# Two conditioned linear-attention layers on 8 cores: q tiles, weight roundings and one masked v tile reordered in the engines' queues

### Which function is being tuned?

```python
xn = layernorm(x) * norm_scale + norm_bias
q, k, v = xn @ Wq + bq, xn @ Wk + bk, xn @ Wv + bv   # k and v masked
q = softmax(q over the columns of a head);  k = softmax(k over the rows)
attn = einsum('bhse,bhsd->bhed', k, v)
y = einsum('bhtd,bhed->bhte', q, attn)
scale, shift = split(silu(emb) @ film_emb_W + film_emb_b)   # emb: 1024
h = layernorm(y) * (1 + scale) + shift
x = x + silu(h) @ film_out_W + film_out_b
```

### What does the change do?

On VectorE, in both layers, q tiles 0 and 1 are taken before film chunks 6 and 7 respectively, instead of after both. On ScalarE, in both layers, v tile 3 is masked before the output weights are rounded; and in layer 0 the four roundings of layer 1's v weights no longer stand ahead of all q tiles, but two behind the copy of q tile 0 and two behind the copy of q tile 1. On GpSimd, the low part of gated tile 1 waits until y tile 2 is normalised.

```diff
@@ VectorE, each layer
                 sum_attention(layer)
-                weight_film(layer, range(EMB_CHUNKS - 2, EMB_CHUNKS))
+                take_q(layer, 0)
                 add_film(layer)
-                take_q(layer, 0)
+                weight_film(layer, (EMB_CHUNKS - 2,))
                 take_q(layer, 1)
+                weight_film(layer, (EMB_CHUNKS - 1,))
                 take_q(layer, 2)
@@ ScalarE, each layer
                 mask_v(layer, 2)
+                mask_v(layer, 3)
                 for c in range(CHUNKS):
                     high_weights(layer, O, c)
-                mask_v(layer, 3)
                 if layer == 0:
-                    for m in (K, V):
-                        for c in range(CHUNKS):
-                            high_weights(1, m, c)
+                    for c in range(CHUNKS):
+                        high_weights(1, K, c)
                 exp_q(layer, 0)
                 exp_q(layer, 1)
                 copy_q(layer, 0)
+                if layer == 0:
+                    high_weights(1, V, 0)
+                    high_weights(1, V, 1)
                 exp_q(layer, 2)
                 copy_q(layer, 1)
+                if layer == 0:
+                    high_weights(1, V, 2)
+                    high_weights(1, V, 3)
                 copy_q(layer, 2)
                 exp_q(layer, 3)
@@ GpSimd
             def low_of_gated(layer, t):
+                if t == 1:
+                    pool.wait_ge(yn_ready, nth(layer, 2))
                 pool.wait_ge(g_high_ready, (TILES - 1) * layer + t)
```

### What does the profiler show before the change?

The page is one execution under the profiler, slowest core; times in us unless marked ns, Lnnn a source line. Parts: engine busy times, 40 slices in busy tenths (PEclk is TensorE's granted clock), DMA queues, the critical chain, the costliest instruction groups (busy, mean ns, idle before and its releaser), DMA issues.

```text
span 151.9 us, 2350 instructions; the slowest of 8 cores (148.1 to 151.9 us)
## 1 busy us (share of the span) xinstructions
PE 133.3 (88%) x870; PEld 109.6 (72%) x870; DVE 98.6 (65%) x210; ACT 72.8 (48%) x148; POOL 67.6 (45%) x87
## 2 busy tenths in 40 slices
PE   7377999785999909998979999999999999897992
PEld 7364888474659707898848788877869899884892
DVE  0579967329917960378997987447916747899721
ACT  3152189433671363029639555960880122664730
POOL 4443298999058998010145423291075001014340
PEclk9958699999999975899999999999999999999999
DMA  4797999756848989991000000004300000000233
GB/s 104 157 293 225 299 365 301 250 121 180 255 138 182 305 262 398 273 341 54 0 0 0 4 0 0 0 0 137 143 0 0 6 0 0 0 0 0 73 94 113
DMA packets 10539, 19.27 MB, mean 127 GB/s; under 512 B 1048, under 2 KB 1432, under 8 KB 10528
## 3 DMA queue, kind: packets, MB, share of 16 engines
q1 hardware_dynamic: 10528, 19.13, 42.1%
HBM read 18.08 MB, written 1.05 MB: 126 GB/s over the span
## 4 chain that ended last, share of the span: by engine, by line
PE 49%; DVE 16%; DMA 10%; POOL 10%; ACT 9%; issue 3%; SPq 1%; POOLq 0%; DVEq 0%
PE psum_w L365 27%; PE psum_k L365 8%; DMA raw_weights<-in_L_cond_Wv 6%; DMA raw_weights<-in_L_cond_Wk 4%; PE psum_t L372 4%; POOL w_low_v L1087 3%; ACT turned L989 3%; PE psum_t L502 3%; PE psum_k L490 2%; DVE normed L825 2%; DVE normed L808 2%; POOL x_rstd L1069 2%; POOL turned_low L1081 2%; DVE turned_high L607 2%; POOL ident_pairs L1141 1%
## 5 line engine op out<-in xcount | busy, mean ns | idle before, releaser
L1074 POOL TENSOR_TENSOR y_rstd<-y_var,minus_half 128x1 f32<-128x1 f32 x8 | 4.5, 560 | 39.0 <-DVE y_var L821 39.0
L949 ACT ACTIVATE turned<-psum_t,params 128x128 f32<-128x128 f32 x32 | 12.0, 457 | 11.6 <-PE psum_t L372 11.6
L1087 POOL TENSOR_TENSOR w_low_o<-raw_weights,w_high_o 128x512 fp32r<-128x512 f32 x8 | 10.0, 1289 | 13.7 <-ACT w_high_o L937 13.7
L989 ACT ACTIVATE turned<-psum_t,film_shift,film_scale 128x128 f32<-128x128 f32 x32 | 12.0, 460 | 8.2 <-PE psum_t L372 8.1
L710 DVE TENSOR_REDUCE q_max<-psum_w 128x16 f32<-128x512 f32 (+1 forms) x8 | 5.5, 686 | 11.8 <-PE psum_w L365 11.8
L978 ACT ACTIVATE q<-q 128x512 f32<-128x512 f32 x8 | 4.9, 628 | 17.0 <-DVE q L712 17.0
L1087 POOL TENSOR_TENSOR w_low_q<-raw_weights,w_high_q 128x512 fp32r<-128x512 f32 x8 | 10.4, 1329 | 4.9 <-ACT w_high_q L937 4.9
L1069 POOL TENSOR_TENSOR x_rstd<-x_var,minus_half 128x1 f32<-128x1 f32 x8 | 5.6, 695 | 15.8 <-DVE x_var L597 15.8
L757 DVE SCALAR_TENSOR_TENSOR film_shift_rows<-raw_weights,emb_cols,film_shift_rows 128x512 f32<-128x512 f32 x14 | 11.7, 839 | 0.6
L365 PE MATMUL psum_k<-w_high_k,turned_high 128*128 128x512 f32 x32 | 10.2, 411 | 1.6 <-DVE turned_high L607 1.6
L962 ACT ACTIVATE v<-psum_w,v_mask 128x512 f32<-128x512 f32 x8 | 5.5, 688 | 12.1 <-PE psum_w L365 12.1
(11 more groups left out here) (137 smaller groups left out, 333.6 us busy)
## 6 DMA issues: line engine op xcount, KB each, us to landing
raw_weights<-in_L_cond_film_emb_W SPq DMA_DIRECT2D x4, 1024.0 KB, 14.4
raw_weights<-in_L_cond_W_emb SPq DMA_DIRECT2D x4, 1024.0 KB, 10.7
raw_weights<-in_L_cond_Wv SPq DMA_DIRECT2D x2, 1024.0 KB, 9.5
raw_weights<-in_L_cond_Wq SPq DMA_DIRECT2D x2, 1024.0 KB, 12.1
x_rows<-in_x SPq DMA_DIRECT2D x4, 256.0 KB, 6.6
raw_weights<-in_L_cond_Wk SPq DMA_DIRECT2D x4, 256.0 KB, 6.7
raw_weights<-in_L_cond_film_out_W SPq DMA_DIRECT2D x1, 1024.0 KB, 6.7
raw_weights<-in_L_cond_Wk SPq DMA_DIRECT2D x1, 1024.0 KB, 7.0
```

The source lines that it names most:

```text
L949: act.activation(turned[:, t, c, :], first_xT(c) if first else psum_t[:, t % 2, c, :], ACT.Identity, scale=params[:, layer, LN_SCALE + c:L ...
L989: act.activation(turned[:, t, c, :], psum_t[:, t % 2, c, :], ACT.Silu, scale=film_scale[:, layer, c:c + 1], bias=film_shift[:, layer, c:c ...
L1087: pool.tensor_tensor(w_low[m][:, c, :], slot[:, c, :], w_high[m][:, c, :], ALU.subtract)\
```

### How fast was the old version?

| what | us |
|---|---|
| median of 3 runs | 154.28 (154.04 to 154.94) |
| profiled execution, its own time | 153.66 |
| its span, slowest core (core 7) | 151.9 |
| spans of the eight cores | 148.1 to 151.9 |
| TensorE busy on core 7 | 133.3 (88%) |
| VectorE busy | 98.6 (65%) |
| ScalarE busy | 72.8 (48%) |
| GpSimd busy | 67.6 (45%) |

### Faster or slower?

Run time went down by 4.7%.

| | before | after |
|---|---|---|
| median us (4 runs each) | 154.61 (154.04 to 154.97) | 147.18 (146.50 to 147.88) |
| ratio to before | | 0.953, 95% interval 0.9446 to 0.9615 |
| spans of the eight cores | 148.1 to 151.9 | 143.1 to 146.0 |
| the same core (7) | 151.9 | 143.7 |

What follows compares the result with a forecast made beforehand. Layer 0 was taken as bound by TensorE's wait for the first exponentiated q tile. Gains 4.06 + 2.41 + 0.3 + 1.3 = 8.1, less 0.8: 154.3 - 8.1 + 0.8 = 147.0 us, 8 in 10 between 145.4 and 149.8.

Steps and rivals of the forecast that it cites:

- The wait in ScalarE's queue goes: Layer 0, after the second q product: TensorE's 4.06 us idle for the first exponentiated q tile goes.
- One queue named as the cause: Layer 0: q tiles shifted early, held by ScalarE's four v roundings, which began at 54.46 and took 2.18 us.
- The low clock goes with the idle time: Layer 0, third q product: the low clock after TensorE's idle stretch goes with it, 2.41 us gained.
- GpSimd's subtraction held back: Both layers: y tile 2 is normalised alone, 0.55 for 1.34 us; TensorE gains up to 0.7 each, 1.3 together.
- V tile 3 masked earlier: Masking v tile 3 ahead of the output weights starts the attention product 0.3 us earlier.
- The 0.8 us to be given back: Loss of 0.8 us: GpSimd ends low v weights near 62.4, not 60.1; gated tile 1's low may end last.
- the way to a slower kernel: V roundings delay q tiles 2, 3 and y factors by the wait removed; low clock returns; 155.5 us; slower 0.02.

### Why was the prediction right, and where its accounts were off?

**The main cause.** In layer 0 TensorE stood idle ahead of its first q turn, 2.5 to 4.1 us by core, and on seven of eight cores ran the next product at the low clock. Two queues held the q tile back at the same time: ScalarE's, in which the roundings of layer 1's v weights waited for their DMA transfer, and VectorE's, in which two film chunks stood ahead of the q tile. Taking away the first alone gave 1.3 us (153.36, ratio 0.9799 to 0.9999), the second alone nothing (154.86), both together 5.8 us (148.80), all against 154.63. The whole change gave 7.4 us (154.61 to 147.18); most of the rest is a wait of TensorE for y tile 2 in each layer, which went too (0.74 and 0.69 us).

**The wait in ScalarE's queue goes: right.** The prediction said that the 4.06 us idle on core 7 vanish, because the q tile would be exponentiated near 52 and the second q product ends near 53. After the change the exponential ended at 51.7, the product near 52.4, and no core was idle there. ScalarE reached the first v rounding at 55.06 and found its transfer landed, near 55.5 in the forecast. The stage from the attention product to the first q turn took 7.38 us on all eight cores, where it had taken 10.06 to 11.59.

**One queue named as the cause: incomplete.** The prediction said that the q tiles were ready early and that ScalarE's queue held them. VectorE on core 7 before the change, its two film chunks and then q tile 0:

```profile
50.05 2.77 DVE L757 SCALAR_TENSOR_TENSOR film_shift_rows<-raw_weights,emb_cols,film_shift_rows 128x512 f32<-128x512 f32 x2
...
53.53 0.69 DVE L712 TENSOR_TENSOR q<-psum_w,q_max 128x512 f32<-128x512 f32 x1
```

The tile was shifted at 54.22, 1.1 us after the second product ended, and on two cores ScalarE waited for VectorE even before the change (0.57 us on core 0, 0.39 on core 6). With the v roundings moved alone, the two film chunks took up to 3.56 us and TensorE still stood idle 1.5 to 3.0 us. Where two queues hold the same tile, each one's wait hides the other's, and only both edits together show what they are worth. The prediction's sum was unharmed, since it reckoned with both edits in place.

The film chunks are long where GpSimd works beside them. In the kernel with both orders changed and nothing else, on core 7, a chunk took 1.42 us at 53.33, while GpSimd made low parts of the k weights, and the next took 0.74 at 55.99, while GpSimd waited; in layer 1 of the kernel before, with GpSimd idle, two took 1.54 together. The Trainium skill, "SBUF — State Buffer", section "Who interferes with whom", says that a VectorE instruction with two SBUF inputs contends with a GpSimd instruction that reads SBUF; this trace agrees, with 1.42 us against 0.74. The q tile is read from PSUM, and shifting it takes 0.69 us in both layers.

**The low clock goes with the idle time: right, and shown by itself.** The prediction put 2.41 us on it for core 7; that core gained 2.40 from first to second q turn. The granted clock of that stretch (third number from the end) was 0.63 before, and 1.00 after:

```profile
57.22:63.77 6.55, 6.55 (x26) 5.64 (x27) 0.69 (x1) 1.05 (x2) 2.89 (x3) 0.63 1.00 337
```

With the wait left in place and filled by 14 small matmuls, the stretch took 4.14 to 4.20 us on all cores, and the kernel took 1.8 us less (152.86 against 154.70, ratio 0.9895, 0.9818 to 0.9972). The rest of the kernel was the same, so its load on the chip does not explain the low clock. So the low clock is a consequence of TensorE's idle time, and costs time of its own. The Trainium skill, "TensorE: Matmul & The Clock Gate", section "What's actually happening", has it that the throttled state is the default and that activity releases it; the filled wait agrees.

**GpSimd's subtraction held back: right.** Forecast were 1.3 us in both layers together. With the added wait taken out of the changed kernel, TensorE stood idle for y tile 2 again on all eight cores, 0.73 to 0.74 us in layer 0 and 0.69 in layer 1. The stage from the first output pass to layer 1 took 15.08 instead of 14.28 us, 0.8; the stretch from there to the end took 64.16 instead of 63.58 us on core 7, 0.6. Together 1.4.

**V tile 3 masked earlier: true in the trace, not in the time.** On core 7 the time from the start of the last film product to that of the attention product fell from 1.38 to 0.90 us, 0.48 where 0.3 was forecast. After the change it was 0.89 or 0.90 us on all eight cores; before, four of them took 1.07 to 1.86. But two kernels that differ in this part alone took 149.18 with and 148.80 without it, so its worth in time stays open; the core with the largest gap need not be the one that ends last.

**The 0.8 us to be given back: mis-sized, and the total close partly by luck.** The prediction set 0.8 us against its gains for delays behind GpSimd, which would end the low v weights near 62.4 us and make the held-back subtraction end last. GpSimd ended them at 61.5, and VectorE waits 0.65 us for the first y factor and 0.17 for the second. TensorE felt 0.14 us of it ahead of the first output pass and 0.20 in that pass, 0.34 in all: in both kernels with the two orders changed and no wait on GpSimd, those stages took 3.3 and 15.1 us, in the kernel before 3.2 and 14.9. The held-back subtraction gave its full 0.8 us. Nor did the v roundings between the q copies delay q tiles 2 and 3, as the way to a slower kernel had it: from the second to the fourth q turn core 7 took 5.95 us before and after. So core 7, from whose rows every term was read, gained 8.2 us and not 7.3.

The metric gained 7.4 because it is not core 7's time. Before the change core 7 was the slowest of eight and had the longest wait (4.06 us, on the others 2.52 to 3.53) and a low clock behind it. From the attention product to the end it gained 7.6 us, the eight cores on average 6.0 (104.9 to 98.9). In the two profiled executions the slowest core gained 5.9 us (151.9 to 146.0); in the medians of four executions each, which hold other slowest cores, the gain was 7.4. After the change the slowest was core 1, where the first x tile was there at 7.78 us, on core 7 at 4.38, and whose attention product started 2.45 us later than core 7's; after it, both run to within 0.2 us alike. None of this was in the 0.8 us, so it is in part luck that forecast (147.0) and median (147.18) agree to 0.2 us.

### What carries over to other kernels?

When an engine waits for a tile, follow the tile through every queue that it passes, and ask of each what stands ahead of it; two queues can hold it in parallel, and then an experiment with one edit shows almost nothing of what both give. Work that waits for a DMA transfer belongs behind work whose inputs are ready, even if its own time is small. An idle stretch of TensorE can cost more than the time that it lasts: behind waits of 2.5 to 4.1 us the next product took 1.7 to 3.0 us longer on seven of eight cores, so price a wait with the clock that follows it. And where the cores differ by chance, terms read from the slowest one forecast that core, and not the slowest of the next execution.

### What did the runs show of the hardware that was not expected?

- The length of an idle stretch did not settle whether the low clock followed. Before the change core 6 stood idle for 3.43 us and kept the full clock (4.20 us from turn to turn). With only ScalarE's v roundings moved, core 3 fell to the low clock after 2.46 us, and core 7 kept the full one after 3.00. With only VectorE's order changed, core 4 kept it after 3.75.
- A 128 x 128 float32 matmul of the identity with itself took 0.223 us and shows as two records in the trace (28 for 14 matmuls), where a transpose of the same shape takes about 0.1 (the next instruction starts 0.35 to 0.44 us after the first of four, at the full clock). A filling priced by the transposes came out twice as long as meant.
- After the change all eight cores ran the part from the attention product to the first q turn in step: 7.38 us on each. Their spans (143.1 to 146.0 us) differ by what comes before it: the attention product starts between 43.86 and 47.47 us, and from there to the end the cores need 98.5 to 99.4.
